# Row maxima 28 tiles ahead, and the bias scale broadcast through DRAM ahead of dense attention

## The chip, the core and the metric

The kernel runs on one core of a Trainium2 chip, and nothing else runs beside it. The metric is the device time of one execution in microseconds (us). Of the kernel before there are three timed executions and one more under the profiler, whose trace is read here.

The core has five engines that run their own instruction streams and wait for each other by semaphores: TensorE (PE) multiplies matrices into eight banks of PSUM, VectorE (DVE) and ScalarE (ACT) read PSUM, GpSimd (POOL) works on SBUF alone, and SyncE (SP) issues the DMA transfers. Within one engine, instructions start in the order of the program, so a wait at the head of an engine's stream holds everything behind it.

## The reference

`x` has 2 batches of 2048 tokens of 256 numbers. It is normalised, and two branches start from the result: dense attention with 16 heads of 16 numbers and a bias from the distances of 256 points, and two layers of windowed attention with a gated feed-forward. Their results are multiplied.

```python
xn = _layernorm(x)
# dense attention: 16 heads, 2048 x 2048 scores for each head and batch
attn = einsum('bhnd,bhmd->bhnm', q, k) * hd ** -0.5
dist = sqrt(sum((c[:, None] - c[None, :]) ** 2, -1))          # 256 x 256
core = where(max(dist) > 1e-6, -dist / max(dist), 0.0) * 0.1
attn[..., 1:257, 1:257] += core
attn = softmax(attn)
s = einsum('bhnm,bhmd->bhnd', attn, v) @ W_proj.T + b_proj + _layernorm(xn, gamma, beta)
# two layers: attention over 128-token windows and the one before, then a gated MLP
g = _silu(_L0_ffn_ref(xn, ...))
out = x + s * g
```

The number that the change is concerned with is `max(dist)`, one maximum over all pairs of points; the bias of every head is scaled by it.

## The kernel before

The program has three stages. Stage 1 (up to about 110 us of the profiled execution) takes the tokens in 8 chunks of 512: it normalises them, projects q, k and v, splits q and k into bf16 parts (`split_rest` on DVE, `first_part` and `second_part` on ACT, a subtraction on POOL) and stores the parts in DRAM. Stage 2 (to about 1472 us) is dense attention, head by head. Stage 3 is the two windowed layers and the result.

In stage 2 a head has 128 steps, 16 for each of its 8 groups (2 batches x 4 groups of 512 queries). A step is one tile of scores: `scores_to_exp(h, step)` on PE (4 matmuls, line 1475), then an exponential on ACT into the ring `probs` (line 919). In 8 steps of 16 PE also multiplies halves of four finished tiles by the values (`weighted`, line 1492, placed by `PV_PLAN`). The softmax needs the maximum of each row before the scores are made with it: `max_tile` (PE, line 1460) makes plain scores with queries as rows, two tiles to a pair, and `max_pair` (DVE, line 1145) reduces a pair. The constant `LEAD`, `KB + 10` = 26, says how many tiles these maxima run ahead of the score steps: PE makes pair `(step + LEAD) // 2` behind every odd step, and in the prologue `LEAD` tiles before step 0. Max tiles use PSUM banks 4 to 7, a pair two of them, so pair n waits until DVE has reduced pair n - 2. The exponentials' tiles use banks 0 to 2.

Eight pairs make a group. When they are reduced, POOL combines them (`split_max`: four `row_max` operations on line 641, a cast and a subtraction), DVE turns the result (`turn_shift`, a transpose on line 1165, placed behind the first pair of the next group) and POOL copies it into `q_aug` (`save_shift`, line 657). POOL serves two more things in the same stream: `apply_bias` multiplies the first three tiles of each batch by `bias_exp` (line 635), and `copy_values` puts the next values into `v_cur` (line 625), which has to wait until PE has multiplied by the old ones. `serve_head` is POOL's order of them.

`bias_exp` is made ahead of stage 2. In the last chunk but one DVE takes the differences of the points, in the last one it adds the squares (line 1113), ACT takes the root (line 885), DVE the maximum of each partition (line 1123), POOL the maximum over partitions (`partition_all_reduce`, line 619). DVE makes the scale from it (lines 1175 to 1181), ACT the exponential (line 908), and DVE sets one row to one (line 1185) and gives `bias_ready`, for which POOL waits before `serve_head(0)`.

PE enters stage 2 behind two waits: all splits are done (banks 2 to 5 are free), and ACT has copied the last values out of banks 6 and 7 (`v_saved`, line 894); then `aug_loaded[0]`, 12 loads of head 0's `q_aug` and `k_aug`. ACT enters it when SP has given `phase1_end`, which SP does behind the 12 loads of the second batch (`load_aug(0, 1)`).

## Time and profile before

| | us |
|---|---|
| median of 3 runs | 2928.08 |
| lowest and highest | 2927.03, 2929.26 |
| the profiled execution, whole | 2928.38 |
| its span, first to last instruction | 2926.6 |
| PE busy in the span | 2883.0 (99%) |
| DVE, ACT, POOL busy | 2336.9, 2222.5, 1265.3 |

The page shows one execution. Times in rows are counted from the first instruction; the execution's own time is 1.78 us more than the span. A row of the time line says when an instruction or a run of equal ones started, how long it took, its engine and line, what it writes and reads, and in brackets how long its engine stood idle before it and who ended that. "PEclk" and the granted clock say which share of its 2.4 GHz TensorE was given: it has two levels, 1.2 and 2.4 GHz, so 0.50 is the lower. The trace's "L" numbers are lines of the kernel before.

### The profile page before, as it was taken

The page shows a single profiled execution, that of the slowest core. Times are in us where ns is not written, and L with a number is a line of the kernel's source. Part 1 is how long each engine was busy: PE and PEld are TensorE (multiplying, and loading weights), DVE is VectorE, ACT ScalarE, POOL GpSimd, SP SyncE. Part 2 cuts the span into 40 slices and gives each one's busy share as a digit, 9 for nine tenths or more (in the row PEclk, how much of TensorE's full clock was granted, in tenths as well). Part 3 has the DMA queues.
Part 4 walks back from the last instruction along what each step waited for, and adds up shares of the span by engine and source line. Part 5 has one row for each costly group of instructions (what it writes and reads, how often), then busy time and mean ns, then how long its engine had stood idle before and what let it go on. Part 6 is the DMA issues. An engine that isn't in the chain of part 4 may idle for free.

```text
span 2926.6 us, 107289 instructions
## 1 busy us (share of the span) xinstructions
PE 2883.0 (99%) x44160; PEld 2025.9 (69%) x44160; DVE 2336.9 (80%) x4346; ACT 2222.5 (76%) x4251; POOL 1265.3 (43%) x2348
## 2 busy tenths in 40 slices
PE   8899999999999999999999999999999999999998
PEld 4467666655667755767657777777777777777776
DVE  7899999999999999999856776777677677767765
ACT  4599999999999999999966666666666666666664
POOL 5432333333333323332345455555555554555554
PEclk9899999999999999999999999999999999999999
DMA  7631111111111111111121111111111111111110
GB/s 233 211 115 41 49 49 45 43 49 49 41 46 49 49 39 48 49 49 39 44 65 45 36 31 37 40 47 44 30 37 33 47 45 36 31 38 39 47 43 5
DMA packets 157393, 154.78 MB, mean 53 GB/s; under 512 B 17794, under 2 KB 130946, under 8 KB 156930
## 3 DMA queue, kind: packets, MB, share of 16 engines
q1 hardware_dynamic: 156930, 148.15, 16.3%
q8 instruction: 346, 5.67, 0.8%
q14 instruction: 117, 0.96, 0.1%
HBM read 89.37 MB, written 58.72 MB: 51 GB/s over the span
## 4 chain that ended last, share of the span: by engine, by line
PE 95%; DVE 2%; POOL 1%; ACT 1%; issue 1%; SPq 0%; DMA 0%; POOLq 0%; DVEq 0%; ACTq 0%
PE banks L1534 29%; PE banks L1492 15%; PE banks L1460 15%; PE banks L1475 14%; PE banks L1601 4%; PE banks L1549 4%; PE banks L1639 4%; PE banks L1568 3%; PE banks L1616 2%; PE banks L1429 1%; PE banks L1626 1%; DVE pair_max L1145 1%; PE banks L1447 1%; POOL row_max L641 1%; PE banks L1714 0%
## 5 line engine op out<-in xcount | busy, mean ns | idle before, releaser
L1145 DVE TENSOR_REDUCE pair_max<-banks 128x1 f32<-128x1024 f32 x1024 | 1212.4, 1214 | 106.9 <-PE banks L1460 76.4
L919 ACT ACTIVATE probs<-banks 128x512 f32<-128x512 f32 x2048 | 1186.5, 599 | 99.3 <-PE banks L1475 13.1
L1475 PE MATMUL banks<-q_aug,k_aug 98*32 98x512 bf16 x8192 | 845.7, 381 | 0.2
L1460 PE MATMUL banks<-k_aug,q_aug 96*32 96x512 bf16 x8192 | 663.0, 383 | 8.5 <-DVE pair_max L1145 3.8
L1492 PE MATMUL banks<-probs,v_cur 128*32 128x256 f32 x8192 | 655.7, 379 | 2.1 <-POOL probs L635 2.0
L1492 PEld LDWEIGHTS banks<-probs,v_cur 128*32 128x32 f32 x8192 | 319.3, 111 | 144.1 <-issue 2.4
L1460 PEld LDWEIGHTS banks<-k_aug,q_aug 96*32 96x32 bf16 x8192 | 276.8, 97 | 188.2 <-DVE pair_max L1145 60.2
L641 POOL TENSOR_SCALAR row_max<-pair_max 128x1 f32<-128x1 f32 x508 | 139.6, 278 | 611.0 <-DVE pair_max L1145 603.1
L1475 PEld LDWEIGHTS banks<-q_aug,k_aug 98*32 98x32 bf16 x8192 | 287.3, 95 | 150.4 <-ACT probs L919 4.7
L1534 PEld LDWEIGHTS banks<-hnT,w_sb 128*64 128x64 f32 (+1 forms) x5632 | 308.5, 137 | 25.1 <-ACT hnT L998 25.1
L1534 PE MATMUL banks<-hnT,w_sb 128*64 128x128 f32 (+1 forms) x5632 | 323.9, 275 | 0.9 <-ACT hnT L998 0.9
L730 POOL TENSOR_TENSOR norms<-norms,half_power 128x4 f32<-128x4 f32 (+1 forms) x192 | 232.4, 1220 | 181.1 <-DVE norms L1254 181.1
L939 ACT ACTIVATE masked<-banks 128x512 f32<-128x512 f32 x128 | 76.5, 598 | 302.1 <-DVE masked L1222 267.4
L1266 DVE CUSTOM_DVE_ANT_0 masked<-banks,mask,norms 128x256 f32<-128x256 f32 x512 | 212.3, 479 | 43.9 <-PE banks L1601 43.9
L1534 PE MATMUL banks<-wqkv_sb,xT 128*64 128x512 f32 x1024 | 246.2, 602 | 0.0
L1245 DVE TENSOR_REDUCE norms<-masked 128x8 f32<-128x512 f32 x128 | 87.1, 681 | 170.5 <-ACT masked L939 170.5
L657 POOL COPY q_aug<-shift_rows 2x128 bf16<-2x128 bf16 x512 | 146.0, 285 | 161.8 <-DVE shift_rows L1165 138.4
L1534 PE MATMUL banks<-pT,w_sb 128*64 128x128 f32 x3072 | 181.7, 274 | 0.0
L1325 DVE SCALAR_TENSOR_TENSOR pT<-banks,b_sb,pT 128x128 f32<-128x128 f32 (+1 forms) x384 | 113.2, 343 | 74.0 <-PE banks L1534 72.6
L1534 PEld LDWEIGHTS banks<-pT,w_sb 128*64 128x64 f32 x3072 | 169.2, 137 | 3.8
L983 ACT COPY pT<-banks 128x1024 f32<-128x1024 f32 x128 | 123.3, 1015 | 60.9 <-PE banks L1616 60.9
L757 POOL TENSOR_TENSOR oT<-row_sums,one 128x512 f32<-128x512 f32 x64 | 66.5, 1040 | 208.1 <-DVE row_sums L1284 208.1
(143 smaller groups left out, 4020.5 us busy)
## 6 DMA issues: line engine op xcount, KB each, us to landing
acc_scratch<-acc_sb SPq DMA_DIRECT2D x128, 256.0 KB, 2.5
heads_win<-acc_scratch SPq DMA_DIRECT2D x512, 64.0 KB
q_aug<-q_parts SPq DMA_DIRECT2D x192, 64.0 KB, 2.2
k_aug<-k_parts SPq DMA_DIRECT2D x192, 64.0 KB, 2.2
q_parts<-parts SPq DMA_DIRECT2D x16, 384.0 KB, 3.1
k_parts<-parts SPq DMA_DIRECT2D x16, 384.0 KB, 4.1
x_in<-in_x SPq DMA_DIRECT2D x10, 512.0 KB, 4.9
xT_scratch<-xnT SPq DMA_DIRECT2D x8, 512.0 KB, 5.4
```

The costliest lines, as they stand in the source:

```text
L641: last = nc.gpsimd.tensor_scalar(row_max[:, q:q + 1], pair_max[:, group % 2, q, 0:1], pair_max[:, group % 2, q, 1:2], None, ALU.max)
L657: nc.gpsimd.tensor_copy(cols[:, :, g, :], shift_rows[g * TURN:g * TURN + SHIFT_ROWS]).then_inc(shift_saved, 1)
L730: nc.gpsimd.tensor_tensor(norm, norm, half_power[:, 0:last - first], ALU.pow).then_inc(inv_norms, 1)
L919: nc.scalar.activation(probs[:, step % PRING, :], banks[:, ring(h, step), :], ACT.Exp, scale=SCALE).then_inc(prob_ready, 1)
L983: nc.scalar.copy(pT[:, b, first:first + LH // 2].rearrange("p h c (r t) -> p r (h c) t", r=2), banks[:, lanes(b) + first // 2:lanes(b) + f ...
L1145: nc.vector.tensor_reduce(pair_max[:, group % 2, q, half:half + 1], banks[:, 4 + 2 * (t % 2):6 + 2 * (t % 2), :], AX.XY, ALU.max).then_inc ...
L1266: last = nc.vector.tensor_tensor_reduce(masked[:, b, p, :], banks[:, lanes(b) + p // 2, col:col + 2 * WINDOW], mask[:], norms[:, b, head_a ...
L1460: last = nc.tensor.matmul(banks[m:m + CT, 4 + t % 4, :], q_aug[0:TERM_ROWS, b, q * P + m:q * P + m + CT], k_aug[0:TERM_ROWS, b, kq * BANK: ...
L1475: last = nc.tensor.matmul(banks[m:m + CT, ring(h, step), :], k_aug[0:AUG, b, kb * P + m:kb * P + m + CT], q_aug[0:AUG, b, qc * CHUNK:(qc + ...
L1492: last = nc.tensor.matmul(banks[CT * g:CT * g + VW, 3, cols], v_cur[:, b, first + g, :], probs[:, (group * KB + first + g) % PRING, cols], ...
L1534: last = nc.tensor.matmul(out[first:first + size], stationary[:, first:first + size], moving, start=start, stop=stop)
L1549: last = nc.tensor.matmul(out, tokens, weights, start=(f == 0), stop=(f == 1))
```

## The change

It has five parts. `LEAD` goes from 26 to 28. `serve_head` takes the row maxima of group 5 before it copies the next head's values, where the copy came first. The maximum over partitions no longer runs on POOL: SP stores the 128 partial maxima in DRAM, loads them back into every partition (`dmax_all`), and DVE reduces that. What makes the partial maxima moves up in DVE's stream in the last chunk, and the scale's four operations move from behind the first 8 pairs to behind 11; the exponential of the bias goes behind the first three steps of head 0, and its row of ones to POOL. PE's wait for `v_saved` moves behind the first pair, and PE makes the score tiles of steps 0, 1 and 2 between pairs 11, 12 and 13 instead of behind all of them.

```diff
 AUG = TERM_ROWS + SHIFT_ROWS
-LEAD = KB + 10
+LEAD = KB + 12
 TURN = 32
...
 FIRST_STEP = 9
+EARLY = SRING
...
     res_dram = nc.dram_tensor("res_scratch", (T, D), F32, kind="Internal").ap()
+    dmax_dram = nc.dram_tensor("dmax_scratch", (P, 1), F32, kind="Internal").ap()
     acc_dram = nc.dram_tensor("acc_scratch", (B, HEADS, P, N), F32, kind="Internal").ap()
...
         dmax = sb("dmax", [P, 8], F32)
+        dmax_all = sb("dmax_all", [P, P], F32)
         v_all = sb("v_all", [P, T // P, D], F32)
...
         dist_red = sem("dist_red")
+        dmax_stored = sem("dmax_stored")
+        dmax_in = sem("dmax_in")
         dist_scale = sem("dist_scale")
...
                                      xn2[:]).then_inc(res_stored, 16)
+                    if mb == NMB - 1 and not ahead2 and not ahead:
+                        sp.wait_ge(dist_red, 1)
+                        sp.dma_start(dmax_dram, dmax[:, 0:1]).then_inc(dmax_stored, 16)
                     sp.wait_ge(part3, c * NMB + (mb + 1))
...
                     load_aug(0, 0)
+            sp.wait_ge(dmax_stored, 16)
+            sp.dma_start(dmax_all[:], dmax_dram.rearrange("p o -> (p o)").partition_broadcast(P)).then_inc(dmax_in, 16)
             for mb in range(NMB):
...
                                             ALU.subtract).then_inc(part3, 1)
-                if not ahead2 and not ahead:
-                    pool.wait_ge(dist_red, 1)
-                    nc.gpsimd.partition_all_reduce(dmax[:, 1:2], dmax[:, 0:1], P, RMAX).then_inc(dist_red, 1)
             pool.wait_ge(v_copied, 2)
...
                 apply_bias(h, 1)
+                split_max(h, QC + 1)
                 if next_head is not None:
...
                     copy_values(next_head, 0)
-                for group in range(QC + 1, GROUPS + (next_head is not None)):
+                for group in range(QC + 2, GROUPS + (next_head is not None)):
                     split_max(h, group)
...
             save_shift(0, 0)
+            pool.wait_ge(dist_exp, 1)
+            nc.gpsimd.memset(bias_exp[0:1, 0, :], 1.0).then_inc(bias_ready, 1)
             pool.wait_ge(bias_ready, 1)
...
             nc.scalar.sem_inc(acc_saved, 1)
-            act.wait_ge(dist_scale, 1)
-            nc.scalar.activation(bias_exp[:], dist[:], ACT.Exp, scale=dmax[:, 4:5]).then_inc(dist_exp, 1)
             for h, steps, ends in turns():
...
                     group, kb = step // KB, step % KB
+                    if h == 0 and step == EARLY:
+                        act.wait_ge(dist_scale, 1)
+                        nc.scalar.activation(bias_exp[:], dist[:], ACT.Exp, scale=dmax[:, 4:5]).then_inc(dist_exp, 1)
                     if ends and step >= STEPS:
...
             for c, it, u, ahead, ahead2 in chunks(nc.vector):
-                split_rest(c, 0)
-                residual(c, u)
                 if not ahead:
...
                     nc.vector.tensor_tensor(dist[:], dist[:], dtmp[:], ALU.add).then_inc(dist_step, 2)
+                split_rest(c, 0)
+                residual(c, u)
                 split_rest(c, 1)
+                if not ahead:
+                    dve.wait_ge(dist_sqrt, 1)
+                    nc.vector.tensor_reduce(dmax[:, 0:1], dist[:], AX.XY, ALU.max).then_inc(dist_red, 1)
                 if ahead2:
...
                     norm_variance(c + 2, u)
-                if not ahead:
-                    dve.wait_ge(dist_sqrt, 1)
-                    nc.vector.tensor_reduce(dmax[:, 0:1], dist[:], AX.XY, ALU.max).then_inc(dist_red, 1)
                 split_rest(c, 3)
...
             turn_shift(0, 0)
+            for t in range(PAIRS // GROUPS, LEAD // 2 - EARLY):
+                max_pair(0, t)
+            dve.wait_ge(dmax_in, 16)
+            nc.vector.tensor_reduce(dmax[:, 1:2], dmax_all[:], AX.X, ALU.max).then_inc(dist_red, 1)
             dve.wait_ge(dist_red, 2)
-
             nc.vector.tensor_scalar(dmax[:, 2:3], dmax[:, 1:2], DIST_MIN, None, ALU.max).then_inc(dist_step, 1)
...
             nc.vector.tensor_tensor(dmax[:, 4:5], dmax[:, 5:6], dmax[:, 3:4], ALU.mult).then_inc(dist_scale, 1)
-            for t in range(PAIRS // GROUPS, LEAD // 2):
+            for t in range(LEAD // 2 - EARLY, LEAD // 2):
                 max_pair(0, t)
-            dve.wait_ge(dist_exp, 1)
-            nc.vector.memset(bias_exp[0:1, 0, :], 1.0).then_inc(bias_ready, 1)
             for h, steps, ends in turns():
...
             pe.wait_ge(rest_ready, NMB * (NCHUNK + 1))
-            pe.wait_ge(v_saved, NCHUNK + 1)
...
             pe.wait_ge(aug_loaded[0], AUG_LOADS)
-            for t in range(LEAD):
+            for t in range(LEAD - 2 * EARLY):
+                if t == 2:
+                    pe.wait_ge(v_saved, NCHUNK + 1)
                 max_tile(0, t)
             pe.wait_ge(minus_set, 1)
+            for step in range(EARLY):
+                scores_to_exp(0, step)
+                for t in range(LEAD + 2 * (step - EARLY), LEAD + 2 * (step - EARLY) + 2):
+                    max_tile(0, t)
             for h, steps, ends in turns():
...
-                    if not (ends and step >= STEPS):
+                    if not (ends and step >= STEPS or h == 0 and step < EARLY):
                         scores_to_exp(h, step)
```

Three places show how instructions move; a row is one instruction with its line, what it writes and reads, its shape, and how many equal ones follow each other. The first is PE where stage 1 ends (L1447, the last values) and stage 2 begins: L1460 are max tiles (8 matmuls to a pair), L1475 score tiles (4 matmuls to a step). Before:

```order
L1447 MATMUL banks<-wv_sb,xnT 128x256 x8
L1460 MATMUL banks<-k_aug,q_aug 32x512 x104
L1475 MATMUL banks<-q_aug,k_aug 32x512 x8
L1460 MATMUL banks<-k_aug,q_aug 32x512 x8
L1475 MATMUL banks<-q_aug,k_aug 32x512 x8
L1460 MATMUL banks<-k_aug,q_aug 32x512 x8
L1475 MATMUL banks<-q_aug,k_aug 32x512 x8
L1460 MATMUL banks<-k_aug,q_aug 32x512 x8
```

Of the change (L1458 values, L1470 max tiles, L1485 score tiles):

```order
L1458 MATMUL banks<-wv_sb,xnT 128x256 x8
L1470 MATMUL banks<-k_aug,q_aug 32x512 x88
L1485 MATMUL banks<-q_aug,k_aug 32x512 x4
L1470 MATMUL banks<-k_aug,q_aug 32x512 x8
L1485 MATMUL banks<-q_aug,k_aug 32x512 x4
L1470 MATMUL banks<-k_aug,q_aug 32x512 x8
L1485 MATMUL banks<-q_aug,k_aug 32x512 x4
L1470 MATMUL banks<-k_aug,q_aug 32x512 x16
L1485 MATMUL banks<-q_aug,k_aug 32x512 x4
L1470 MATMUL banks<-k_aug,q_aug 32x512 x8
```

The 13 pairs ahead of the first score tile become 11, three score tiles stand alone between the next pairs, and pairs 13 and 14 follow each other with no scores between them.

The second place is DVE from the last chunk of stage 1 (L1098 splits, L1113 the added squares, L1123 the partial maxima) into stage 2 (L1145 maxima of pairs). Before:

```order
L1113 TENSOR_TENSOR dist<-dist,dtmp 128x768
L1098 TENSOR_TENSOR rest<-banks,parts 128x512 x2
L1123 TENSOR_REDUCE dmax<-dist 128x1
L1098 TENSOR_TENSOR rest<-banks,parts 128x512
L1145 TENSOR_REDUCE pair_max<-banks 128x1 x8
```

Of the change, the same stretch (L1121 the added squares, L1108 splits, L1101 the residual, L1127 the partial maxima, L1155 pairs):

```order
L1121 TENSOR_TENSOR dist<-dist,dtmp 128x768
L1108 TENSOR_TENSOR rest<-banks,parts 128x512
L1101 SCALAR_TENSOR_TENSOR xn<-xn,ratio,gamma_sb 128x256 x4
L1108 TENSOR_TENSOR rest<-banks,parts 128x512
L1127 TENSOR_REDUCE dmax<-dist 128x1
L1108 TENSOR_TENSOR rest<-banks,parts 128x512 x2
L1155 TENSOR_REDUCE pair_max<-banks 128x1 x8
```

The added squares move ahead of all four splits, and the partial maxima from between the third and fourth split to between the second and third.

The third place is POOL in the middle of head 0 (and alike in heads 1 to 14), where the second batch begins: L635 the bias, L625 the copy of the next values, L641, L645 and L647 the row maxima, L657 their copy into `q_aug`. Before:

```order
L635 TENSOR_TENSOR probs<-probs,bias_exp 128x256 x2
L635 TENSOR_TENSOR probs<-probs,bias_exp 1x256
L625 COPY v_cur<-v_all 128x16x16
L641 TENSOR_SCALAR row_max<-pair_max 128x1 x4
L645 CAST shift<-row_max 128x4
L647 TENSOR_TENSOR shift<-row_max,shift 128x4
L657 COPY q_aug<-shift_rows 2x4x32 x4
```

Of the change (L641 the bias, L647 to L653 the row maxima, L663 their copy, L631 the values):

```order
L641 TENSOR_TENSOR probs<-probs,bias_exp 128x256 x2
L641 TENSOR_TENSOR probs<-probs,bias_exp 1x256
L647 TENSOR_SCALAR row_max<-pair_max 128x1 x4
L651 CAST shift<-row_max 128x4
L653 TENSOR_TENSOR shift<-row_max,shift 128x4
L663 COPY q_aug<-shift_rows 2x4x32 x4
L631 COPY v_cur<-v_all 128x16x16
```

The copy of values changes places with one group's row maxima; the number of operations stays.

## Rows read from the trace of the kernel before

**Rows 1.** The page: first line, and a DMA issue (us to landing last).

```profile
span 2926.6 us, 107289 instructions
...
k_aug<-k_parts SPq DMA_DIRECT2D x192, 64.0 KB, 2.2
```

**Rows 2.** Chain that ended last: start, us, what.

```profile
131.16 0.85 PE banks L1460 x8
...
178.01 1.02 POOL row_max L641 x4
...
1353.14 1.02 POOL row_max L641 x4
```

**Rows 3.** Windows: length, busy of each engine, PEclk, DMA share, GB/s.

```profile
110.00:126.00 16.00, 11.81 (x100) 1.90 (x104) 14.38 (x20) 2.64 (x3) 2.61 (x7) 0.54 0.65 201
```

**Rows 4.** Time line of PE at the start of stage 2.

```profile
110.67 1.21 PE L1460 MATMUL banks<-k_aug,q_aug 96*32 96x512 bf16 x16 [2.71 <-ACT v_all L894]
...
136.16 0.64 PE L1492 MATMUL banks<-probs,v_cur 128*32 128x256 f32 x8 [1.98 <-POOL probs L635]
...
139.03 0.61 PE L1460 MATMUL banks<-k_aug,q_aug 96*32 96x512 bf16 x8 [0.72 <-DVE pair_max L1145]
139.48 0.39 PE L1475 MATMUL banks<-q_aug,k_aug 98*32 98x512 bf16 x4
```

**Rows 5.** Time line of DVE across the end of stage 1.

```profile
107.32 0.94 DVE L1123 TENSOR_REDUCE dmax<-dist 128x1 f32<-128x768 f32 x1
108.18 0.68 DVE L1098 TENSOR_TENSOR rest<-banks,parts 128x512 f32<-128x512 f32 x1
111.34 9.49 DVE L1145 TENSOR_REDUCE pair_max<-banks 128x1 f32<-128x1024 f32 x8 [2.48 <-PE banks L1460]
...
122.19 5.97 DVE L1145 TENSOR_REDUCE pair_max<-banks 128x1 f32<-128x1024 f32 x5
```

**Rows 6.** Time line of ACT across the end of stage 1.

```profile
106.10 1.06 ACT L865 CAST parts<-banks 128x512 bf16<-128x512 f32 x2
...
109.42 1.00 ACT L894 COPY v_all<-banks 128x1024 f32<-128x1024 f32 x1
122.21 1.28 ACT L908 ACT_TABLE_LOAD   x1 [11.79 <-SPq L472]
...
127.37 1.09 ACT L919 ACTIVATE probs<-banks 128x512 f32<-128x512 f32 x2 [2.94 <-PE banks L1475]
```

**Rows 7.** Time line of POOL at the start of stage 2.

```profile
116.67 0.38 POOL L619 PARTITION_ALL_REDUCE dmax<-dmax  x1 [5.93 <-issue]
...
133.82 2.08 POOL L635 TENSOR_TENSOR probs<-probs,bias_exp 128x256 f32<-128x256 f32 x3 [10.56 <-ACT probs L919]
```

**Rows 8.** Time line of SP's DMA issues ahead of stage 2.

```profile
103.30 2.74 SPq L433 DMA_DIRECT2D k_aug<-k_parts  x6
...
119.10 2.73 SPq L433 DMA_DIRECT2D k_aug<-k_parts  x6
```

**Rows 9.** Time line of PE in the middle of a head.

```profile
264.39 0.51 PE L1475 MATMUL banks<-q_aug,k_aug 98*32 98x512 bf16 x4
264.99 0.61 PE L1460 MATMUL banks<-k_aug,q_aug 96*32 96x512 bf16 x8
```

**Rows 10.** Time line of POOL in the middle of the same head.

```profile
257.19 2.10 POOL L635 TENSOR_TENSOR probs<-probs,bias_exp 128x256 f32<-128x256 f32 x3 [2.84 <-ACT probs L919]
261.49 0.40 POOL L625 COPY v_cur<-v_all 128x256 f32<-128x256 f32 x1 [2.21 <-PE banks L1492]
```

**Rows 11.** Time line of DVE in the middle of the same head.

```profile
263.51 0.31 DVE L1165 STREAM_TRANSPOSE shift_rows<-shift 128x128 bf16<-128x128 bf16 x1 [0.33 <-POOL shift L647]
```

**Rows 12.** Time line of POOL at the start of the next head.

```profile
299.23 2.10 POOL L635 TENSOR_TENSOR probs<-probs,bias_exp 128x256 f32<-128x256 f32 x3 [2.84 <-ACT probs L919]
...
303.50 0.28 POOL L641 TENSOR_SCALAR row_max<-pair_max 128x1 f32<-128x1 f32 x1 [1.41 <-DVE pair_max L1145]
```

**Rows 13.** Time line of ACT at the end of stage 2.

```profile
1457.93 7.97 ACT L919 ACTIVATE probs<-banks 128x512 f32<-128x512 f32 x16
```

More of the change, by code:

```diff
@@ L13 @@
 AX = mybir.AxisListType
-RMAX = bass.bass_isa.ReduceOp.max
 BANK = 512
```

## The prediction

> **What bounds the kernel now.** The span is 2926.6 us [rows 1] in an execution of 2928.38 us, 0.30 above the median of 2928.08. I read first the chain of work that ended last: in stage 2 it is PE nearly everywhere, and the reader is to look for what interrupts it. From 145 to 1450 us the only pieces of the chain that are not PE are a POOL row maximum and the DVE pair behind it, once per head, first at 178.01 and last at 1353.14 [rows 2]: fifteen places, (1353.14 - 178.01) / 14 = 83.94 us apart, so a step takes 83.94 / 128 = 0.656 us. Then I read the windows and the time line of each engine where stage 2 begins. There PE is not the bound: DVE reduces a pair in 9.49 / 8 = 1.19 us [rows 5], while PE makes one in 0.85 us [rows 2] at the lower clock (0.54 granted from 110 to 126, [rows 3]). PE's waits there are 2.71 us for ACT's copy of the values, short ones for DVE's pairs, 1.98 us for POOL's bias and 0.72 us for a pair [rows 4]. From 139.48 us on, where step 14 of head 0 begins, PE runs without a gap until the first of the fifteen places. So the change is worth what it moves step 14 by, plus the fifteen waits, plus what the tail gains.
>
> **The prologue, to step 14.**
>
> *Earlier start.* The first max tile needs the last split of stage 1 and head 0's loads. The partial maximum (0.94 us, from 107.32) stood ahead of the last split, which began at 108.18 [rows 5]. The change puts that maximum where DVE waited for ACT's casts. The casts still end at 106.10 + 1.06 = 107.16 [rows 6], the two last splits follow them, and the last one begins 108.18 - 107.32 = 0.86 us earlier and ends at 108.0. The sixth k load is issued at 103.30 + 2.74 x 5/6 = 105.6 [rows 8] and lands 2.2 later [rows 1], at 107.8. With `v_saved` no longer ahead of pair 0, PE starts at about 108.1 instead of 110.67. But pair 1 still needs the copy of the values, which shifts with the splits and ends at 109.56 instead of 110.42 [rows 6]. DVE started 0.67 us behind PE (110.67 to 111.34, [rows 4, 5]), so it reduces pair 1 from 110.3; before it was 111.34 + 1.19 = 112.53. DVE sets the pace from there: **2.2 us earlier**. Bounds: nothing if a load or a split comes as late as the copy did, 2.6 if pair 1 waits for nothing.
>
> *The scale on DVE.* Its four operations move behind three more pairs, the row of ones leaves DVE, and a 128x128 reduction comes in. The trace has none of that shape: it lies between nothing and the 0.94 us of 128x768 [rows 5], and nearer a sixth of that, 0.16, by its elements. About as much leaves DVE with the row of ones: net zero, bounds -0.3 and +0.9.
>
> *The bias.* POOL's first product starts at 133.82 after 10.56 us [rows 7]. ACT's first two exponentials end at 127.37 + 1.09 = 128.46 [rows 6], DVE's five pairs at 122.19 + 5.97 = 128.16 [rows 5] with the row of ones right behind: from 128.5 on nothing is missing, and 5.3 us are silent. An equal stretch, 5.93 us put down to "issue", stands ahead of the partition reduction [rows 7]. I read both as a change of POOL's loaded code, there and back, which goes when the reduction goes. In the change ACT must first see `phase1_end`, which SP gives behind loads that end at 119.10 + 2.73 = 121.83 [rows 8], and two issues of 0.46 us (2.74 / 6) later than before: 122.8. The table load of 1.28 us [rows 6] then ends at 124.1, three exponentials at 7.97 / 16 = 0.50 us [rows 13] at 125.6 or, behind step 2's tile, 126; the exponential of the bias, 128x768, by 127 if it takes the 0.94 us of DVE's same shape; POOL's row of ones and three products of 2.08 us [rows 7] by 129.5. PE needs them at step 10, four steps ahead of the 135.4 found below: 132.8. So the **1.98 us** [rows 4] go, with 3 us to spare. The 0.72 us wait at 139.03 [rows 4] came from row maxima that queued on POOL behind the late products: **0.72 us**.
>
> *The broadcast.* It replaces 0.38 us on POOL [rows 7] by a store and a load. DVE wants the result behind pair 10, at 110.3 + 7 x 1.19, about 1 us for the first shift, and 3 x 1.19: about 123. Both transfers stand ahead of the 12 loads, whose second six start at 119.10 [rows 8] and the first six 2.73 before, at 116.4. Issued as late as that, and at 2.2 us [rows 1], the load lands at 118.6; at twice that, 120.8. So it costs nothing, and without this cover a microsecond for each one it is late.
>
> *The 28 tiles.* By step 14 PE has made one pair more than before, 0.85 us at the lower clock [rows 2], where PE's own work is the bound: **-0.85 us**. The three early score tiles only fill PE's waits for DVE.
>
> Together 2.2 + 1.98 + 0.72 - 0.85 = **4.05 us**: step 14 begins at 135.4 instead of 139.48.
>
> **The clock.** PE fell to 1.2 GHz right after the idle 2.71 us; 74% of busy time (11.81 of 16, [rows 3]) did not bring it back, and at 131.16 it was still there [rows 2]. In the change the idle stretch is nearly gone, but then PE at 2.4 GHz works 0.45 us (eight matmuls, 139.03 to 139.48, [rows 4]) of each 1.19. I take it to fall as before. The Trainium skill, "TensorE: Matmul & The Clock Gate", section "Why this matters for your kernels", asks that no long idle gap be left between bursts of matmuls; its section on a second failure mode adds that frequent short idles throttle too. By the first rule alone the clock would stay up and the gain would be that of rival 2; by the second, that of the forecast.
>
> **The middle of each head.** At 264.39 PE begins four score matmuls and only at 264.99 the next pair [rows 9]; four matmuls take 0.45 / 2 = 0.22, so 0.38 us are lost. The cause: POOL ended the bias products at 257.19 + 2.10 = 259.29, waited to 261.49 to copy values [rows 10], and only then combined the maxima. DVE's transpose therefore came at 263.51, after waiting for POOL [rows 11], and the pairs behind it late. In the change the row maxima go first, and the pair that they need comes two steps, 1.31 us, earlier. How that fits is seen at the next head's start, where the order already is so: the products end at 299.23 + 2.10 = 301.33, and the last of four row maxima starts at 303.50 after waiting 1.41 for its pair [rows 12], so POOL was done with the other three at 302.09. With the pair ready at 302.1 too, the last maximum (0.28), a cast and a subtraction (together under 0.9, an estimate) end at 303.0; DVE's next pair ends at 302.1 + 1.19 = 303.3. That is 0.3 us to spare. Behind it `PV_PLAN` puts two products between PE's pairs of steps 5 and 7 where otherwise there is one, so the following pair comes 0.45 us later: 0.7 us until PE is touched. The copy of values comes about a microsecond later, for a head that starts 40 us on. **15 x 0.38 = 5.7 us.** Bounds: nothing, if POOL is not what DVE waits for, and 5.7.
>
> **The tail.** The last 28 steps, not 26, have no max tiles beside them and go at ACT's 0.50 us [rows 13] instead of 0.656: **0.3 us**.
>
> Sum: 4.05 + 5.7 + 0.3 = 10.05. That makes 2918.3 of the profiled 2928.38, and **2918.0** of the median, which I forecast.
>
> **Rivals.**
> 1. The forecast, chance 0.52, with an inner range of 2916.6 to 2919.5: the start may differ by 0.5 us and the pairs at the lower clock by one.
> 2. The clock stays at 2.4 GHz, 0.24. Pairs 14 to 17 with their steps then go at DVE's 1.19 us instead of PE's 2 x 0.85: 4 x 0.51 = 2.0, less one transpose of 0.31 [rows 11]: 1.7 more, 2916.3.
> 3. The prologue gives back some, 0.10: each microsecond costs up to one once the broadcast lands past 123 or `phase1_end` comes past 125. At 127.5 the time is 2920.5, and I count up to 2922. For it speaks SP's single full stream, against it the 3 us to spare.
> 4. The fifteen waits stay, 0.07: 2918.0 + 5.7 = 2923.7. For it speaks that DVE is 91% busy there by pace (1.19 of 1.31); against it, that its idle time was put down to POOL.
> 5. Slower, 0.04: with 28 tiles the maxima behind the bias products, at both batches' starts of every head but one, 31 places, come late for DVE. Beyond 0.7 us each 0.1 us costs 3.1. At 1.0 us of lateness the 4.35 us of prologue and tail are used up and nearly 5.9 more are lost; at 1.2 us the time is 2939. For it speaks the length of the products, against it the 0.7 us.
> 6. The parts do nothing or cancel, 0.03: 2928.
>
> **How the numbers follow.** A change of 0.2%, 5.9 us, is about what a measurement of this kernel can tell from none; the three runs spread over 2.2. Rivals 1 to 3 lie below 2922.2: faster 0.86. Rivals 4 and 6: same 0.10. Rival 5: slower 0.04. The range 2914.8 to 2922.2 holds the first three.
>
> **What would show it.** PE's first max tile near 108 and DVE's second pair near 110.3; no silent stretch on POOL, its products done before 130; step 14 at about 135.4; the clock at 0.5 from shortly after 110 to past 131; no POOL row maximum in the chain from 145 us on, and heads 83.56 us apart. The forecast is wrong if DVE waits for the broadcast, if ACT's first exponential comes past 126, or if a transpose still waits for POOL in the middle of a head.

## The result, and the profile after

The changed kernel takes 2923.03 us (median of 16 runs, 2920.40 to 2926.18), the kernel before 2928.61 on the same chip (16 runs). The ratio is 0.9981, with a 95% interval of 0.9974 to 0.9988: 5.6 us faster, where about 10 were forecast, and 0.8 us above the range. The profiled execution took 2923.25 us, and its span is 2921.5.

The prediction took the start of step 14 of head 0 as its mark: what comes before it is the prologue, what comes after it the heads, the tail and stage 3. PE's time line of the changed kernel at the start of stage 2:

```profile
108.25 0.62 PE L1470 MATMUL banks<-k_aug,q_aug 96*32 96x512 bf16 x8 [0.97 <-DVE rest L1108]
109.57 1.43 PE L1470 MATMUL banks<-k_aug,q_aug 96*32 96x512 bf16 x16 [0.70 <-ACT v_all L903]
...
127.59 2.17 PE L1470 MATMUL banks<-k_aug,q_aug 96*32 96x512 bf16 x16 [3.07 <-DVE pair_max L1155]
131.48 0.62 PE L1485 MATMUL banks<-q_aug,k_aug 98*32 98x512 bf16 x4 [1.72 <-ACT probs L929]
...
140.66 0.39 PE L1485 MATMUL banks<-q_aug,k_aug 98*32 98x512 bf16 x4
```

Beside [rows 4], PE starts 2.4 us earlier, and the wait for POOL's bias is gone. But two new waits stand later, 3.07 us for a pair of DVE and 1.72 us for an exponential of ACT, and step 14 begins at 140.66: not 4.05 us earlier than before (139.48) but 1.2 later. From there to the end of the span it is 2921.5 - 140.66 = 2780.8 us, before it was 2926.6 - 139.48 = 2787.1. So stages 2 and 3 gained 6.3, and the prologue lost 1.2 where it was to gain 4.05.

Who is late is seen on DVE and ACT. DVE's time line, then ACT's:

```profile
125.48 0.29 DVE L1186 TENSOR_REDUCE dmax<-dmax_all 128x1 f32<-128x128 f32 x1 [2.43 <-DMA dmax_all<-dmax_scratch]
```

```profile
129.54 1.28 ACT L929 ACT_TABLE_LOAD   x1 [20.02 <-SPq L481]
...
132.28 0.95 ACT L921 ACTIVATE bias_exp<-dist,dmax 128x768 f32<-128x768 f32 x1
```

DVE waits 2.43 us for the broadcast. ACT gets `phase1_end` (line 481) only at 129.5; before it began its table load at 122.21 [rows 6], and 122.8 was forecast for the signal. Both lead back to SP. SP's DMA issues (start, duration of the issue), and then the issues from 108 to 135 us with the median time from issue to landing as the last column:

```profile
109.92 0.64 SPq L463 DMA_DIRECT2D k_parts<-parts  x1
110.60 1.33 SPq L460 DMA_DIRECT2D dmax_scratch<-dmax  x1
112.04 1.05 SPq L463 DMA_DIRECT2D k_parts<-parts  x1
120.51 0.35 SPq L472 DMA_DIRECT2D dmax_all<-dmax_scratch  x1
123.68 2.65 SPq L437 DMA_DIRECT2D q_aug<-q_parts  x6
126.38 2.73 SPq L437 DMA_DIRECT2D k_aug<-k_parts  x6
```

```profile
k_parts<-parts SPq DMA_DIRECT2D x2, 384.0 KB, 7.9
...
dmax_all<-dmax_scratch SPq DMA_DIRECT2D x1, 64.0 KB, 4.9
dmax_scratch<-dmax SPq DMA_DIRECT2D x1, 0.5 KB, 9.9
```

The smallest transfer is the slowest: the 512 bytes of `dmax_scratch` take 9.9 us, and the load behind them is issued only at 120.51. The last `k_parts` store, issued behind the small one, holds up the 12 loads of batch 1. The chain of the changed kernel that ended last has it as one piece:

```profile
112.04 11.56 DMA k_parts<-parts
...
130.83 0.61 ACT probs L929
```

Before, the two `k_parts` stores had a median of 4.4 us; the 7.9 above is the middle of 4.3 for the store issued ahead of the small one and 11.6 for the one behind it. POOL did what was forecast, but behind a late ACT: no silent stretch stands between the row of ones and the products.

```profile
133.35 0.30 POOL L687 MEMSET bias_exp<- 1x256 f32 x1 [12.31 <-ACT bias_exp L921]
133.73 2.08 POOL L641 TENSOR_TENSOR probs<-probs,bias_exp 128x256 f32<-128x256 f32 x3
...
216.26 2.10 POOL L641 TENSOR_TENSOR probs<-probs,bias_exp 128x256 f32<-128x256 f32 x3 [4.59 <-ACT probs L929]
...
1387.00 2.12 POOL L641 TENSOR_TENSOR probs<-probs,bias_exp 128x256 f32<-128x256 f32 x3 [4.58 <-ACT probs L929]
```

The last two rows are the same place of heads 1 and 15: (1387.00 - 216.26) / 14 = 83.62 us per head. Before, these products started at 215.35 and 1390.53: 83.94.

The windows of the changed kernel (length, busy time of PE, PEld, DVE, ACT and POOL, then the granted clock, DMA share, GB/s; the first is the stretch of [rows 3]), and then two short ones out of the same time:

```profile
110.00:126.00 16.00, 12.10 (x104) 2.24 (x100) 13.22 (x18) 0.00 (x0) 2.25 (x6) 0.57 0.37 120
126.00:133.00 7.00, 3.60 (x32) 0.91 (x36) 4.96 (x7) 3.45 (x5) 0.00 (x0) 0.61 0.65 190
133.00:145.00 12.00, 11.96 (x176) 5.23 (x172) 9.86 (x10) 9.83 (x18) 6.18 (x18) 0.80 0.50 204
...
125.00:127.00 2.00, 0.00 (x0) 0.00 (x0) 1.42 (x6) 0.00 (x0) 0.00 (x0) 1.00 0.47 139
128.00:137.00 9.00, 7.20 (x68) 2.24 (x64) 5.47 (x5) 6.38 (x11) 3.50 (x9) 0.50 0.85 307
```

PE works 3.60 of 7 us from 126 to 133, and from 133 to 145 the granted clock is still 0.80 (1.00 before). The two short windows show what lies behind these means: the higher level came back once while PE stood idle (1.00 from 125 to 127), was gone again when PE went on (0.50 from 128 to 137), and by the trace's record of the clock returned for good at 137.81.

### The profile page after: what moved, and what is told of

Read it like the earlier page. It is cut to its first block, busy times and chain, and to the rows that moved or that the text cites. A ratio compares the mean times of both kernels' runs of the same rounds, so it can differ in the third digit from the quotient of the medians.

```text
span 2921.5 us, 107289 instructions
## 1 busy us (share of the span) xinstructions
PE 2880.9 (99%) x44160; PEld 2215.9 (76%) x44160; DVE 2365.1 (81%) x4346; ACT 2221.9 (76%) x4251; POOL 1267.3 (43%) x2348
## 4 chain that ended last, share of the span: by engine, by line
PE 94%; DVE 3%; issue 1%; ACT 1%; DMA 1%; SPq 0%; POOL 0%; POOLq 0%; DVEq 0%; ACTq 0%
PE banks L1550 29%; PE banks L1485 15%; PE banks L1470 15%; PE banks L1502 15%; PE banks L1617 4%; PE banks L1565 4%; PE banks L1655 4%; PE banks L1584 3%; PE banks L1632 2%; PE banks L1642 1%; DVE xn L1101 1%; DVE xn L1091 0%; PE banks L1730 0%; DVE rest L1108 0%; DMA k_parts<-parts 0%
## 5 line engine op out<-in xcount | busy, mean ns | idle before, releaser
L1155 DVE TENSOR_REDUCE pair_max<-banks 128x1 f32<-128x1024 f32 x1024 | 1229.0, 1222 | 82.6 <-PE banks L1470 42.1
L1485 PE MATMUL banks<-q_aug,k_aug 98*32 98x512 bf16 x8192 | 1085.1, 382 | 2.0 <-ACT probs L929 1.7
L1470 PE MATMUL banks<-k_aug,q_aug 96*32 96x512 bf16 x8192 | 791.3, 383 | 7.3 <-DVE pair_max L1155 5.2
L1502 PE MATMUL banks<-probs,v_cur 128*32 128x256 f32 x8192 | 768.9, 379 | 0.2
L1485 PEld LDWEIGHTS banks<-q_aug,k_aug 98*32 98x32 bf16 x8192 | 456.9, 95 | 100.0 <-ACT probs L929 8.5
L1502 PEld LDWEIGHTS banks<-probs,v_cur 128*32 128x32 f32 x8192 | 443.6, 111 | 71.5 <-ACT acc_sb L911 0.8
L1470 PEld LDWEIGHTS banks<-k_aug,q_aug 96*32 96x32 bf16 x8192 | 396.0, 98 | 117.1 <-DVE pair_max L1155 16.3
L647 POOL TENSOR_SCALAR row_max<-pair_max 128x1 f32<-128x1 f32 x508 | 139.9, 278 | 628.3 <-DVE pair_max L1155 624.8
L663 POOL COPY q_aug<-shift_rows 2x128 bf16<-2x128 bf16 x512 | 146.0, 285 | 122.5 <-DVE shift_rows L1175 99.0
L993 ACT COPY pT<-banks 128x1024 f32<-128x1024 f32 x128 | 123.3, 1015 | 61.0 <-PE banks L1632 61.0
```

Source lines behind the costliest of these rows:

```text
L647: last = nc.gpsimd.tensor_scalar(row_max[:, q:q + 1], pair_max[:, group % 2, q, 0:1], pair_max[:, group % 2, q, 1:2], None, ALU.max)
L663: nc.gpsimd.tensor_copy(cols[:, :, g, :], shift_rows[g * TURN:g * TURN + SHIFT_ROWS]).then_inc(shift_saved, 1)
L993: nc.scalar.copy(pT[:, b, first:first + LH // 2].rearrange("p h c (r t) -> p r (h c) t", r=2), banks[:, lanes(b) + first // 2:lanes(b) + f ...
L1155: nc.vector.tensor_reduce(pair_max[:, group % 2, q, half:half + 1], banks[:, 4 + 2 * (t % 2):6 + 2 * (t % 2), :], AX.XY, ALU.max).then_inc ...
L1470: last = nc.tensor.matmul(banks[m:m + CT, 4 + t % 4, :], q_aug[0:TERM_ROWS, b, q * P + m:q * P + m + CT], k_aug[0:TERM_ROWS, b, kq * BANK: ...
L1485: last = nc.tensor.matmul(banks[m:m + CT, ring(h, step), :], k_aug[0:AUG, b, kb * P + m:kb * P + m + CT], q_aug[0:AUG, b, qc * CHUNK:(qc + ...
```

## The experiments

Two theories were set against each other. Theory 1: the store of 128 values of 4 bytes is itself slow and holds up the transfers beside it. Theory 2: it is late because SP's queue is full there, as the prediction's third rival had it. The table gives, for each run, where step 14 of head 0 begins (from PE's time line), the rest of the span, the median of all runs and the ratio to the kernel before, timed on the same chip.

| kernel | step 14 | from there to the end | median us | ratio (95%) |
|---|---|---|---|---|
| before | 139.48 | 2787.1 | 2928.61 | 1 |
| changed | 140.66 | 2780.8 | 2923.03 | 0.9981 (0.9974 to 0.9988) |
| e1_rows_store | 134.73 | 2780.4 | 2918.49 | 0.9962 (0.9950 to 0.9975) |
| e2_act_queue | 138.78 | 2782.3 | 2922.89 | 0.9980 (0.9971 to 0.9989) |
| e3_end_first | 136.88 | 2780.6 | 2920.10 | 0.9970 (0.9957 to 0.9982) |
| e4_no_broadcast | 144.29 | 2779.6 | 2928.20 | 0.9999 (0.9990 to 1.0008) |
| e5_weights_late | 142.06 | 2783.5 | 2926.14 | 0.9992 (0.9983 to 1.0002) |
| e6_cells16 | 135.21 | 2779.4 | 2916.14 | 0.9956 (0.9943 to 0.9970) |
| m1_mend_only | 140.52 | 2782.2 | 2922.99 | 0.9986 (0.9977 to 0.9995) |
| m2_lead_only | 141.67 | 2807.2 | 2949.93 | 1.0077 (1.0063 to 1.0091) |
| m3_rows_lead26 | 134.33 | 2783.9 | 2914.94 | 0.9958 (0.9945 to 0.9972) |
| b2_rows26_end_first | 133.76 | 2780.0 | 2916.32 | 0.9960 (0.9946 to 0.9973) |

Executions of one kernel spread over some 2 to 7 us here, so the places in the trace tell more than medians a few us apart. How well a place repeats is seen in kernels whose code is the same up to it. Two kernels below (p1, p2) are the changed one with stores added behind its last output: their step 14 begins at 141.14 and 141.24, against 140.66. m1_mend_only has the start of the kernel before: its step 14 begins at 140.52, against 139.48. So a place in one trace is good to about 1 us, and the loss of 1.2 us in the prologue may be anything from 0.1 to 1.8; that the 4.05 us did not come is clear of it.

**The layout of the store (e1_rows_store).**

```diff
-  sp.dma_start(dmax_dram, dmax[:, 0:1]).then_inc(dmax_stored, 16)
+  sp.dma_start(dmax_dram, dmax_rows[0:P:TURN, :]).then_inc(dmax_stored, 16)
...
-  nc.vector.tensor_reduce(dmax[:, 0:1], dist[:], AX.XY, ALU.max).then_inc(dist_red, 1)
+  dve.wait_ge(dmax_step, 1)
+  nc.vector.tensor_reduce(dmax_col[:, 0:1], dist[:], AX.XY, ALU.max).then_inc(dmax_step, 1)
+  dve.wait_ge(dmax_step, 2)
+  nc.vector.transpose(dmax_rows[:], dmax_col[:]).then_inc(dist_red, 1)
```

> The changed kernel with the store of the maxima laid out otherwise: DVE turns the column of 128 maxima into four rows of 32, and SP stores these four rows of 128 bytes at the same place in its stream, in place of 128 values of 4 bytes. The load is unchanged. Theory 1 (the 128 small elements are what is slow, and they hold up what stands behind them on their DMA engine): the store lands about 4.4 us after its issue, as the k_parts stores did in the kernel before, instead of 9.9; the last k_parts store lands by 116.5 instead of 123.6; the load lands by 120; phase1_end is given near 122.5 instead of 129.5; DVE does not wait for the load. PE's step 3 then follows pair 13 at about 127.4 instead of 131.48, step 14 begins at 136.5 instead of 140.66, and the time is 4.1 us below the changed kernel's: 2919. Theory 2 (the store and the last k_parts store are late because SP's queue is full there, however the store is laid out): both land as late as before, time 2923.

SP's issues in e1_rows_store:

```profile
110.64 1.30 SPq L463 DMA_DIRECT2D dmax_scratch<-dmax_rows  x1
112.07 0.93 SPq L466 DMA_DIRECT2D k_parts<-parts  x1
114.31 0.34 SPq L475 DMA_DIRECT2D dmax_all<-dmax_scratch  x1
115.96 3.16 SPq L440 DMA_DIRECT2D q_aug<-q_parts  x6
```

The load, which waits for the store, is issued 3.7 us after it (114.31 - 110.64) and not 9.9; the loads of batch 1 begin at 115.96 instead of 123.68, and ACT's table load at 122.33. DVE waits for nothing. Step 14 begins at 134.73, 5.9 us earlier than in the changed kernel. Theory 1 holds; step 14 comes even 1.8 earlier than the 136.5 that were expected.

**Another queue (e2_act_queue).** ACT issues the unchanged store.

```diff
-  sp.wait_ge(dist_red, 1)
-  sp.dma_start(dmax_dram, dmax[:, 0:1]).then_inc(dmax_stored, 16)
...
+  act.wait_ge(dist_red, 1)
+  nc.scalar.dma_start(dmax_dram, dmax[:, 0:1]).then_inc(dmax_stored, 16)
```

> The changed kernel with the store of 128 values of 4 bytes issued from ACT's queue behind ACT's copy of the values (109.5), and gone from SP's stream. Theory 1, first form (the small elements hold one DMA engine, whichever queue they come from): the store still takes 8 to 10 us, the last k_parts store lands near 121, phase1_end comes near 127.5, the time is 2921 to 2922. Theory 1, second form (they hold only their own queue): the store still lands near 118.5, but k_parts lands at 115.2; the load lands near 123, the loads of batch 1 end at 124.5, the time is 2919 to 2920. Theory 2 (SP's full stream is the cause): the store lands within 4 us, and the time is 2919.

The DMA issues of e2_act_queue from 107 to 135 us:

```profile
k_parts<-parts SPq DMA_DIRECT2D x2, 384.0 KB, 11.2
...
dmax_scratch<-dmax ACTq DMA_DIRECT2D x1, 0.5 KB, 9.3
```

From a queue of its own the store still takes 9.3 us, and now both `k_parts` stores, issued 2 to 3 us behind it on SP's queue, take 11.2. So it holds up stores of another queue as well, as theory 1 has it in its first form; whether it does so by one DMA engine, the run does not tell. The Trainium skill, "DMA: Bandwidth & Descriptors", section "Issuing engines are not separate DMA queues", says that transfers run on the same DMA engines whichever engine issues them; by that rule moving the store to ACT does not take it out of the way of SP's stores, and the 11.2 us agree. Step 14 begins 1.9 us earlier than in the changed kernel all the same (138.78), with the store issued at 108.04 by ACT where SP issued it at 110.60; the median, 2922.89, does not show it.

**The store by itself (p1_stores_alone, p2_stores_apart).** Eight stores, and in the second kernel six, go from SBUF to DRAM behind the last output, each waited for before the next is issued; each kernel ran once.

```diff
+  sp.dma_start(w128x4b[:], ident[:, 0:1]).then_inc(probe_in, 16)
+  sp.wait_ge(probe_in, 16)
...
```

> The changed kernel with eight stores from SBUF to DRAM behind its last output, each alone on SP's queue and waited for before the next: 128, 64 and 32 values of 4 bytes, 128 pieces of 16, 64 and 512 bytes, 4 of 128, 1 of 512. The time is longer by their sum and says nothing else. Theory 1 (many small elements on one DMA engine): 128 values of 4 bytes take 8 to 10 us here too, with nothing else moving, 64 take about 6, 32 about 4, and 4 of 128 bytes and 1 of 512 bytes take about 2. The 128 pieces of 16, 64 and 512 bytes tell whether the number of pieces sets the time (all three as slow as 128 values of 4 bytes) or their size (512 bytes fast, 16 slow). Theory 2 (the full queue): 128 values of 4 bytes take 2 to 3 us here, as the rest.

> As p1_stores_alone, with other shapes, each alone on SP's queue and waited for before the next: 128 values of 4 bytes, 128 pieces of 8 bytes, 128 values of 4 bytes whose places in DRAM lie 64 bytes apart, the same 512 bytes apart, 16 values of 4 bytes, and 128 values of 4 bytes once more. The time is longer by their sum and says nothing else. If it is the size of a piece alone that makes the store slow, the two with places apart take about 8 us like the first and the last. If the slow thing is that neighbours of 4 bytes lie in the same stretch of DRAM, those with places apart take about 1.5 us, as the pieces of 16 bytes did. 8 bytes tell whether the step lies below or above them.

SP's issues in p1_stores_alone, then in p2_stores_apart; the time of a store is the distance to the next row. The names say pieces x bytes of each.

```profile
2918.59 0.33 SPq L607 DMA_DIRECT2D w128x4b<-ident  x1
2926.66 0.55 SPq L609 DMA_DIRECT2D w64x4b<-ident  x1
2933.68 0.34 SPq L611 DMA_DIRECT2D w32x4b<-ident  x1
2936.70 0.34 SPq L613 DMA_DIRECT2D w128x16b<-ident  x1
2938.12 0.32 SPq L615 DMA_DIRECT2D w128x64b<-ident  x1
2939.52 0.32 SPq L617 DMA_DIRECT2D w128x512b<-ident  x1
2941.05 0.58 SPq L619 DMA_DIRECT2D w4x128b<-ident  x1
2942.68 0.26 SPq L621 DMA_DIRECT2D w1x512b<-ident  x1
```

```profile
2923.32 0.33 SPq L605 DMA_DIRECT2D w128x4b<-ident  x1
2931.66 0.33 SPq L607 DMA_DIRECT2D w128x8b<-ident  x1
2934.37 0.32 SPq L609 DMA_DIRECT2D apart64x4b<-ident  x1
2935.77 0.32 SPq L611 DMA_DIRECT2D apart512x4b<-ident  x1
2937.17 0.32 SPq L613 DMA_DIRECT2D w16x4b<-ident  x1
2938.48 0.33 SPq L615 DMA_DIRECT2D again128x4b<-ident  x1
```

The last store of p2_stores_apart has no row behind it; its time from issue to landing is in the list of DMA issues:

```profile
again128x4b<-ident SPq DMA_DIRECT2D x1, 0.5 KB, 7.6
```

With nothing else moving, 128 neighbouring values of 4 bytes take 8.07, 8.34 and 7.6 us; theory 2 is out, for no other transfer fills the queue here. 64 take 7.02, 32 take 3.02, 16 take 1.31. 128 pieces of 8 bytes take 2.71, of 16 bytes 1.42, of 64 bytes 1.40, of 512 bytes 1.53. And the same 128 values of 4 bytes, with their places in DRAM 64 or 512 bytes apart, take 1.40. So neither the number of pieces nor their size is slow alone: it is many pieces of 4 bytes that lie side by side in DRAM.

**Pieces of 16 bytes in place (e6_cells16).**

```diff
-  dmax_dram = nc.dram_tensor("dmax_scratch", (P, 1), F32, kind="Internal").ap()
+  dmax_dram = nc.dram_tensor("dmax_scratch", (P, 4), F32, kind="Internal").ap()
...
-  sp.dma_start(dmax_dram, dmax[:, 0:1]).then_inc(dmax_stored, 16)
+  sp.dma_start(dmax_dram, dmax_cells[:]).then_inc(dmax_stored, 16)
...
```

> The changed kernel with the store made of 128 pieces of 16 bytes (each maximum with three zeros behind it) in place of 128 pieces of 4; the load brings 2 KB to each partition in place of 512 bytes, and DVE reduces 512 elements in place of 128. If it is the 4 bytes of a piece that make the store slow, as 1.42 us for 128 pieces of 16 bytes against 8.07 for 128 of 4 alone on the queue say, the store lands within 4.4 us of its issue, the last k_parts store by 116.5, and the time is that of e1_rows_store, 0.3 more for the longer reduction: 2918 to 2919. If the number of pieces is what counts in the full queue, the store lands near 120 as in the changed kernel, and the time is 2923.

The DMA issues of e6_cells16 from 107 to 135 us:

```profile
k_parts<-parts SPq DMA_DIRECT2D x2, 384.0 KB, 4.9
dmax_all<-dmax_scratch SPq DMA_DIRECT2D x1, 256.0 KB, 4.9
...
dmax_scratch<-dmax_cells SPq DMA_DIRECT2D x1, 2.0 KB, 3.8
```

Four times the bytes, in as many pieces, land in 3.8 us. Step 14 begins at 135.21, where the prediction has 135.4, and the median is 2916.14, 2 us below what was expected.

**The signal ahead of the loads (e3_end_first).** `load_aug(0, 1)` moves behind the increment of `phase1_end`.

> The changed kernel with phase1_end given ahead of the 12 loads of batch 1 instead of behind them. phase1_end should come near 123.7 instead of 129.5, right behind the landing of the last k_parts store. If both the broadcast (DVE waits to 125.48) and phase1_end cost time, ACT's first exponential starts at 125, step 3 follows pair 13 at 129.8 instead of 131.48, step 14 begins 1.7 us earlier, and the time is 2921.4. If phase1_end alone is what is late, the whole 4.1 us come back: 2919. If the broadcast alone is, nothing changes: 2923.

ACT's table load begins at 123.42 and DVE still waits 2.23 us for the broadcast. Step 14 begins at 136.88: 3.8 us come back, more than the 1.7 expected where both are late, and short of the 4.1 where only the signal is. The bookkeeping of waits missed the clock: from 133 to 145 us e3_end_first has 1.00 granted, the changed kernel 0.80. PE's wait of 1.72 us is gone, and by the trace's record of the clock the higher level returned 4.8 us earlier (132.97 instead of 137.81). What is left against e1_rows_store is 2.15 us: of the two late things only the broadcast is left, and with it a clock that returned 2.3 us later than there (130.63).

**GpSimd's reduction back (e4_no_broadcast), and the weights later (e5_weights_late).** In e4 the store, the load and DVE's reduction over 128 go, and `partition_all_reduce` stands on POOL again. e5 is e4 with this line:

```diff
-  if group == 0:
+  if group == 1:
       sp.dma_start(wqkv_sb[:], wqkv.rearrange("l (k p) e -> p l k e", p=P)).then_inc(ff_weights, 16)
```

> The changed kernel with GpSimd's reduction over the partitions back in place of the store and the load; all else as changed. SP's stream is then that of the kernel before: k_parts lands near 115.2, phase1_end comes near 122.0, DVE waits for nothing. If the silent stretch of POOL comes with that reduction, it is back (5.3 us ahead of the row of ones or the first product), the products end at 134 to 135, PE waits about 1 us for the bias and 0.7 for the maxima behind it, step 14 begins at 138 and the time is 2920.5 to 2921. If the silent stretch has another cause and was not there for the reduction, nothing is late and the time is 2919. If the transfers are not what makes the changed kernel's start late, the time stays at 2923.

> The kernel of e4_no_broadcast with the 3 MB load of the weights wqkv moved behind the first group of head 0, out of the stretch from 121.7 to 132.3. There POOL's first bias product came 9.1 us after its change of configuration at 126.6, while ahead of the reduction over the partitions it was 5.9. If the weights' transfer makes that change longer, the product comes 5.9 us after it, at 132.5, PE's wait for the bias falls from 5.24 to about 2 us, and the time is 3 us below e4_no_broadcast's: 2925. If the change back takes longer whatever the transfers do, nothing changes: 2928.

POOL's time line in e4_no_broadcast, then in e5_weights_late:

```profile
116.56 0.38 POOL L623 PARTITION_ALL_REDUCE dmax<-dmax  x1 [5.93 <-issue]
...
126.23 0.30 POOL L685 MEMSET bias_exp<- 1x256 f32 x1 [5.31 <-ACT bias_exp L919]
135.69 2.07 POOL L639 TENSOR_TENSOR probs<-probs,bias_exp 128x256 f32<-128x256 f32 x3 [9.16 <-issue]
```

```profile
126.30 0.30 POOL L685 MEMSET bias_exp<- 1x256 f32 x1 [5.16 <-ACT bias_exp L919]
133.47 2.07 POOL L639 TENSOR_TENSOR probs<-probs,bias_exp 128x256 f32<-128x256 f32 x3 [6.88 <-issue]
```

The silent stretch is back with the reduction, and longer than the 5.3 us expected: 9.16. PE waited 5.24 us for the product, its clock, which had returned at 131.75, fell again during that wait (at 135.17; 0.59 from 133 to 145), and step 14 came at 144.29; in the prologue the broadcast, slow as it was, was the better of the two. In the kernel before, the same stretch is hidden in part. The instructions of its line 635 have two changes of POOL's configuration at 123.3, while the product came at 133.82 [rows 7]:

```profile
L635 POOLq MODIFY_POOL_CONFIG  x2: 1/1/1, 123.3 to 123.3; - x2
```

So the stretch there was 10.5 us, and not the 5.3 from 128.5 that the prediction read: up to 128.5 POOL's inputs were missing as well, and from there on nothing else is seen to have held it. In m1_mend_only and m2_lead_only, whose start has the same reduction, it is 10.6. With the weights' 3 MB out of the way it falls from 9.16 to 6.88 (the reduction's own is 5.93): by these two traces the transfer is part of it. Step 14 comes 2.2 us earlier in e5 than in e4; their ratios, 0.9992 and 0.9999, are not told apart. The Trainium skill, "GPSIMD Engine Reference", section "Instruction dispatch", gives about 6 us for the first call of freshly loaded code, with no instruction to be seen; the first change here agrees, the change back took more in the kernel before, in e4 and in e5.

**The middle of the heads (m1_mend_only, m2_lead_only, m3_rows_lead26).** m1 is the kernel before with `split_max(h, QC + 1)` moved ahead of `copy_values(next_head, 0)`, m2 the kernel before with `LEAD = KB + 12`, m3 is e1_rows_store with `LEAD = KB + 10`.

> The kernel before with GpSimd's order mended and nothing else (26 tiles ahead, old start). If the copy of values ahead of the row maxima is what makes DVE wait in the middle of each head, the fifteen waits of 0.38 us go: step 14 of head 0 stays at 139.5, the rest is 5.7 us shorter, the time is 5.7 below the kernel before: 2922.4. If something else makes the transpose late, the time stays at 2928.

> The kernel before with 28 tiles ahead and nothing else. If GpSimd's old order sets when the transpose can come in the middle of a head, the maxima two steps (1.31 us) earlier only make PE wait for the transpose that much longer: 0.38 + 1.31 = 1.69 us per head, 15 x 1.31 = 19.7 us more, and 0.85 more in the start, 0.3 less in the tail: 2948. If two more tiles ahead give the transpose room by themselves, the fifteen waits go and the time is 2923.

> The changed kernel with the store as four rows of 128 bytes (as in e1_rows_store) and 26 tiles ahead instead of 28, the order mended. If the mended order alone takes the fifteen waits away, step 14 begins one pair at the lower clock earlier than in e1_rows_store, 134.73 - 0.85 = 133.9, the tail loses 0.3, and the time is 0.5 below e1_rows_store. If the 28 tiles have a part in the fifteen waits, what is left of them costs 15 us for each us: 2920 and more.

The shares by line of the chain of m1_mend_only from 145 to 1450 us, then a wait of m2_lead_only in the same stretch (us in total, times, longest):

```profile
by line: PE banks L1476 33.4%; PE banks L1493 33.3%; PE banks L1461 33.3%; issue 0.0%
```

```profile
DVE shift_rows L1165 <- POOL shift L647: 31.2, 15, 2.1
```

The mended order alone takes POOL and DVE out of the chain; a head takes 83.61 us. The 28 tiles without it make the fifteen waits worse (2949.93 us, where 2948 was expected): DVE waits 31.2 us for POOL's shift where it was 4.9, and from step 14 to the end it is 20.0 us longer, 1.34 for each of 15 heads, as worked out from the order (1.31). The start of m2, expected to lose 0.85 us, lost 2.2 (141.67), of which about 1 is no more than a place varies. m3 is not told from e1_rows_store by its ratio: with the order mended, 26 or 28 tiles make no difference that shows.

**The signal first, with the short store (b2_rows26_end_first).** m3 with the edit of e3.

> The kernel of m3_rows_lead26 (store as four rows of 128 bytes, 26 tiles ahead) with phase1_end given ahead of the 12 loads of batch 1. If with the short store the loads no longer hold anything up, since ACT then waits for PE's scores and not for phase1_end, nothing changes against m3_rows_lead26: a ratio to the kernel before of 0.996, 2916 to 2918, step 14 near 134. If ACT's start is still on the path, up to 1 us comes back. Beside e6_cells16, which has 28 tiles ahead, it also tells 26 from 28 on one chip: by 0.5 us if the mended order alone does it.

The ratio is 0.9960, m3's is 0.9958: ACT's first exponential waits for PE's scores there and not for SP. The ratios of e1, e6, m3 and b2, all with a short store, lie between 0.9956 and 0.9962, which is 5.6 to 7.3 us below the changed kernel's 0.9981. e6_cells16 has the lowest; the intervals of the four overlap.

## Why the prediction was wrong, point by point

- **Earlier start**, 2.2 us: held. The first pair begins at 108.25 (108.1 forecast), and the second pair waits 0.70 us for the copy.
- **The broadcast, "it costs nothing"**: this is the step that failed, and `phase1_end` "at 122.8" with it. The load was sized from the 2.2 us of a 64 KB load and was to land by 120.8 at the latest; the store ahead of it was given no time of its own. That store took 9.9 us. So the load was issued only at 120.51, took 4.9 us instead of 2.2, and landed at 125.4; and the store held up the last `k_parts` store until 123.6, so the signal came at 129.5. The first six loads of batch 1, which the prediction reckoned back to 116.4, began at 115.24 in the kernel before, so there was a microsecond less of cover too; it decided nothing. The third rival, with both of its conditions (past 123, past 125), is what happened. It counted up to 2922; by its own price, a signal 4.5 us past 125 gives 2922.5, and step 14 came 5.3 us late (140.66 against 135.4). So its price held to about the microsecond that a place varies, and the lateness was larger than it allowed for. With the layout alone altered, e1 and e6 reach step 14 at 134.73 and 135.21 against the 135.4 of the sum, and 2918.49 and 2916.14 us against 2918.0.
- **The scale on DVE**: the reduction took 0.29 us, between nothing and 0.94, 0.13 above the 0.16 taken. Held.
- **The bias**, 1.98, and the late maxima, 0.72: both waits are gone in the changed kernel, though its products ended at 135.8 and not by 129.5; with the store in rows (e1) they end at 128.84. In p2, the changed kernel's start once more, one wait of 0.90 us for a pair of DVE is there. That POOL's silence belongs to the reduction is shown by e4; its size was misread (10.5 us, not 5.3).
- **One more pair ahead**, -0.85: m3 and e1 differ by 0.4 in step 14, b2 and e6, which differ in the store and the order of the signal too, by 1.45. Both point the way that was forecast, but a place is good to about 1 us: neither the sign nor the size is settled.
- **The clock**: it fell as forecast, but then came back for a time while PE stood idle, fell again, and returned at 137.81, where the forecast had one stretch to past 131. PE's work from 128 to 137 ran at the lower level. In e1, with the early scores and without late transfers, it was back at 130.6: the second rival's steady clock did not come about.
- **The middle of each head**, 15 x 0.38 = 5.7: the mechanism is right, no POOL row maximum is in the chain, and the heads are 83.62 us apart (83.56 forecast, 83.94 before): 15 x 0.32 = 4.8. m1 shows that the mended order does it alone. The chain before held the copy of values too (POOL v_cur, 0.5% of it), which the prediction's reading left out; it speaks for the same cause.
- **The tail**, 0.3: not told apart from the spread. From step 14 to the last exponential of stage 2 it is 0.4 us less with 28 tiles than with 26 between e1 and m3 (1325.6, 1326.0) and 0.5 between e6 and b2 (1325.6, 1326.2), but e2, with 28 tiles, takes 1326.0 as well.
- **Rival 5** has a slip: 31 x 0.3 less 4.35 is 4.95 us and not "nearly 5.9". It bears on nothing here, since no such lateness shows in the chain.

The sum: from step 14 to the last exponential of stage 2 the changed kernel takes 1325.9 us where it was 1330.8 (ACT's time line: to 1466.54 and to 1470.31), 4.95 less, of which the heads are 4.8. The prologue lost 1.2. Stage 3, which the change does not touch, took 1454.9 where it was 1456.3, 1.4 less; between the twelve kernels of the table it varies from 1453.8 to 1457.8. Together 5.1 of span, 2926.6 to 2921.5, of which the change accounts for some 3.8; the 1.4 of stage 3 are, as far as these traces show, luck of this pair of executions.

## What to carry to other kernels

A small transfer that stands between two engines can cost by the layout of its pieces and not by its bytes: here the same 512 bytes took 9.9 us or under 4, and the stores that followed, on another queue too, paid with it. When a term of a sum is "hidden" for several us of cover, work out every transfer of the chain separately, and ask which signals stand behind it in the same stream. An order that is mended and a distance that is lengthened should be timed apart: here the one gave the changed kernel all of its gain, and the other, alone, costs 20 us.

## What the runs showed of the hardware

- 128 neighbouring 4-byte values written from 128 partitions to DRAM take 7.6 to 8.3 us alone on SP's queue, 9.3 to 10.9 beside other stores; the same values 64 bytes apart take 1.40, and 128 pieces of 16 bytes 1.42. While they are under way stores issued behind them land late (11.6 us instead of 4.4), and from another queue too (11.2). The mechanism was not tried further, nor why 64 values take nearly as long as 128.
- The Trainium skill, "DMA: Bandwidth & Descriptors", section "Specifications", puts the limit for full rate at 512 bytes and says that smaller writes are read, modified and written back. The runs show no step there: 16, 64 and 512 bytes for each of 128 pieces take 1.42, 1.40 and 1.53 us. These stores are timed one by one, so they do not test the rate; in the time of one store the step lies between 4 and 16 bytes (8 bytes take 2.71), and for 4 bytes it is gone when the places lie apart. Whether reading and writing back is what makes neighbours slow, no run here shows.
- POOL's change back from the reduction over the partitions is silent for 9 to 10.6 us in the four traces in which 3 MB of weights are loaded meanwhile, and for 6.9 in the one without them.
